# LayerNorm statistics joined on GpSimd, two units of x loaded last, and the last tile in column halves

### Which function is being tuned?

```python
def _layernorm(x, axis=-1, eps=1e-05):
    m = jnp.mean(x, axis=axis, keepdims=True)
    v = jnp.var(x, axis=axis, keepdims=True)
    return (x - m) / jnp.sqrt(v + eps)
...
    def _L0_gnn_ref(H, W, A):
        HW = jnp.einsum('bnf,fo->bno', H, W)
        A_norm = jax.nn.relu((A + A.T) * 0.5)
        D = jnp.sum(A_norm, axis=1)
        D_safe = jnp.where(D > 0, D, 1.0)
        d_inv_sqrt = jnp.where(D > 0, D_safe ** (-0.5), 0.0)
        DAD = d_inv_sqrt[:, None] * A_norm * d_inv_sqrt[None, :]
        L_norm = jnp.eye(N, dtype=H.dtype) - DAD
        out = jnp.einsum('nm,bmo->bno', L_norm, HW)
        return jax.nn.relu(out)
    h = jnp.maximum(_layernorm(x, axis=-1), 0.0)
    x = x + _L0_gnn_ref(h, L0_gnn_W, adj)
```

### What was edited?

The aggregation of the LayerNorm statistics leaves VectorE (`bn_aggr`), as do the root on ScalarE and the reciprocal on VectorE for the later units: GpSimd joins the two halves that `bn_stats` leaves and raises to the power -0.5 for all units. Six units of x instead of eight are loaded among the blocks of adj, all within the first two steps; units 6 and 7 come after adj, are normalised on ScalarE in slots 5 and 6, and their row tiles are the last in each group of products (`row_tiles`). For units 4 and 5 GpSimd does the lower split. Block (2, 2) comes before (2, 3), and the last block (3, 3) comes in two halves. The matmuls that keep TensorE busy before the maximum of the degrees wait for the mirrors on VectorE and are six, then eight, where they were seven and seven. The first products wait for the upper part of L and only after four matmuls for the lower one. Later slots are spread anew. The last tile of the result is computed, split, multiplied, scaled, added and stored in two halves of columns, and the product of the tile before it with W comes inside the last part.

The diff, cut to its core:

```diff
-DVE_MIRRORS = (1, 3)
+DVE_MIRRORS = [(1, 3), (1, 3), (1, 3), (1, 3), (1, 3), (1, 3)]
...
-LN_OPS = 7
+LN_OPS = 5
...
-LN_STEPS = (1, 3, 4, 5)
+LN_STEP = 1
...
-IDLE_TURNS = 7
+IDLE_TURNS = (6, 8)
...
+LAST_W_AT = ((0, 4), (1, 1))
 SUMS = 3
+POOL_UNITS = (4, 6)
+EARLY = 6
+LATE_H = (5, 6)
+H_LAG = 1
+EARLY_LO = {4: [4, 5]}
+DSV_AT = (9, 12)
+H_EARLY = [-8, -7, -6, -6, -5, -5]
...
-    steps = [(0, 0), (0, 1), (1, 1), (0, 2), (1, 2), (0, 3), (1, 3), (2, 3), (2, 2), (3, 3)]
...
+    steps = [(0, 0), (0, 1), (1, 1), (0, 2), (1, 2), (0, 3), (1, 3), (2, 2), (2, 3), (3, 3)]
...
-    x_step = [0, 0, 1, 1, 2, 2, 3, 4]
-    stat_slot = [-9, -9, -8, -8, -7, -7, -6, -5]
-    h_slot = [-7, -6, -5, -5, -4, -4, 0, 0]
-    h_slot += [13, 15, 18, 20, 23, 25, 28, 31]
-    h_slot += [T * 2 + 1 + 4 * k for k in range(UNITS)] + [T * 4 + 1 + 4 * k for k in range(UNITS)]
+    x_step = [0, 0, 0, 0, 1, 1]
+    stat_slot = [-10, -10, -10, -10, -9, -9, -1, 0]
+    h_slot = H_EARLY + list(LATE_H)
+    h_slot += [16, 19, 22, 25, 28, 31, 34, 38]
+    h_slot += [41, 44, 48, 51, 54, 57, 60, 63] + [69, 74, 79, 84, 89, 93, 98, 102]
     stat_slot += [max(h_slot[UNITS + k - k % LN_BATCH] - STAT_AHEAD, 0) + k % LN_BATCH for k in range(3 * UNITS)]
 
-    pair_slot = {stat_slot[u]: u // LN_BATCH for u in range(UNITS + LN_BATCH - 1, QUARTERS * UNITS, LN_BATCH)}
-    form_slot = [33 + 10 * i for i in range(HALF)]
-    first_pair_slot = [T * (PLAIN - 1) + 2, T * (PLAIN - 1) + 7]
+    pair_slot = {stat_slot[u]: u // LN_BATCH for u in range(EARLY + LN_BATCH - 1, QUARTERS * UNITS, LN_BATCH)}
+    form_slot = [33 + 21 * i // 2 for i in range(HALF)]
+    first_pair_slot = [T * (PLAIN - 1) + 5, T * (PLAIN - 1) + 9]
...
-            return x_buf(u, b0, b1) if u < UNITS else ps[:, XN_BANK, b0 * P:b1 * P]
+            return x_buf(u, b0, b1) if u < EARLY else ps[:, xn_bank(u), b0 * P:b1 * P]
+
+        def xn_bank(u):
+
+            return T_BANK if u % 2 and h_slot[u] < form_slot[0] else XN_BANK
+
+
+        row_tiles = list(range(EARLY)) + list(range(UNITS, UNITS + EARLY)) + [m for m in range(T) if m % UNITS >= EARLY]
...
-                sp.dma_start(S[:, GRP * i:GRP * (i + 1), j * WIDE:(j + 1) * WIDE],
-                             adj_v[i][:, :, j * WIDE:(j + 1) * WIDE]).then_inc(adj_in[i][j], 16)
+
+                whole = (i, j) != steps[-1]
+                for k0, done in [(0, adj_in[i][j])] if whole else [(0, adj_in[i][j]), (GRP // 2, adj_half)]:
+                    k1 = GRP if whole else k0 + GRP // 2
+                    sp.dma_start(S[:, GRP * i + k0:GRP * i + k1, j * WIDE:(j + 1) * WIDE],
+                                 adj_v[i][:, k0:k1, j * WIDE:(j + 1) * WIDE]).then_inc(done, 16)
...
-                for u in range(UNITS):
+                for u in range(EARLY):
...
-            for u in range(UNITS, 2 * UNITS):
+            for u in range(EARLY, 2 * UNITS):
...
+            b, g = tile_of(TILES - 1)
+            last_sums = sums[:, (TILES - 1) % SUMS, :].rearrange("p (i f) -> p i f", i=GRP)
+            for h in range(2):
+                rows = slice(h * GRP // 2, (h + 1) * GRP // 2)
+                sp.wait_ge(sum_ready, TILES + h)
+                sp.dma_start(out_rows[b, g][:, rows],
+                             last_sums[:, rows]).then_inc(out_half[h], 16)
             for s in range(SUMS):
...
+                mean_e, m2_e, mean_o, m2_o = (stats[:, slot:slot + LN_BATCH, :, i].rearrange("p u b -> p (u b)")
+                                              for i in (1, 2, 4, 5))
+                at = LN_OPS * k
+                pool.wait_ge(stats_ready, first + LN_BATCH)
+                if first >= EARLY + LN_RING * LN_BATCH:
+
+                    pool.wait_ge(xn2_ready, first - (LN_RING - 1) * LN_BATCH - EARLY)
+
+                nc.gpsimd.tensor_tensor(t, mean_e, mean_o, ALU.subtract).then_inc(ln_halves, 1)
+                nc.gpsimd.tensor_tensor(neg_mean, mean_e, mean_o, ALU.add).then_inc(ln_halves, 1)
+                nc.gpsimd.tensor_tensor(v, m2_e, m2_o, ALU.add).then_inc(ln_halves, 1)
+                pool.wait_ge(ln_halves, 6 * k + 1)
+                nc.gpsimd.tensor_tensor(t, t, t, ALU.mult).then_inc(ln_halves, 1)
+                pool.wait_ge(ln_halves, 6 * k + 2)
+                nc.gpsimd.tensor_scalar(neg_mean, neg_mean, -0.5, 0.0, ALU.mult, ALU.add).then_inc(ln_halves, 1)
+                pool.wait_ge(ln_halves, 6 * k + 4)
+                nc.gpsimd.tensor_scalar(t, t, 0.25 * F, EPS * F, ALU.mult, ALU.add).then_inc(ln_halves, 1)
+                pool.wait_ge(ln_halves, 6 * k + 6)
+                nc.gpsimd.tensor_tensor(v, v, t, ALU.add).then_inc(ln_v_ready, 1)
+                pool.wait_ge(ln_v_ready, k + 1)
+                nc.gpsimd.tensor_tensor(y, v, mhalf[:], ALU.pow).then_inc(ln_chain, 1)
+                pool.wait_ge(ln_chain, at + 1)
                 nc.gpsimd.tensor_tensor(t, v, y, ALU.mult).then_inc(ln_chain, 1)
-                pool.wait_ge(ln_chain, at + LN_OPS - 3)
+                pool.wait_ge(ln_chain, at + 2)
...
-                    last.then_inc(xn_ready, 1)
+                    last.then_inc(xn_raw if POOL_UNITS[0] <= u < POOL_UNITS[1] else xn_ready, 1)
+                    if not POOL_UNITS[0] <= u < POOL_UNITS[1]:
+                        continue
+                    pool.wait_ge(xn_raw, u - POOL_UNITS[0] + 1)
+                    nc.gpsimd.tensor_scalar(xn_buf(u), xn_buf(u), 0.0, None, ALU.max).then_inc(xn_ready, 1)
...
+            def split_h_lo(u):
+                pool.wait_ge(h_hi_ready, u + 1)
+                nc.gpsimd.tensor_tensor(hbuf[:, u, 1, :], xn_buf(u), hbuf[:, u, 0, :], ALU.subtract).then_inc(h_lo_pool, 1)
+
+            for u in range(0, EARLY, LN_BATCH):
                 normalise(u)
-            pool.wait_ge(d_ready, 2)
-            for g in range(2):
-                scale_rows(g)
+                for v in EARLY_LO.get(u, []):
+                    split_h_lo(v)
 
             for tau in range(SLOTS):
-                if tau - LN_STEPS[0] in pair_slot:
-                    normalise(pair_slot[tau - LN_STEPS[0]] * LN_BATCH)
-                if tau - LN_STEPS[3] in pair_slot:
-                    normalise(pair_slot[tau - LN_STEPS[3]] * LN_BATCH, 1)
+                if tau in DSV_AT:
+                    if tau == DSV_AT[0]:
+                        pool.wait_ge(d_ready, 2)
+                    scale_rows(DSV_AT.index(tau))
+                if tau - LN_STEP in pair_slot:
+                    normalise(pair_slot[tau - LN_STEP] * LN_BATCH)
...
-            def take_root(k):
-                v, t = (lnt[:, k % LN_RING, i, :] for i in (1, 3))
-                act.wait_ge(ln_v_ready, 2 * (k - UNITS // LN_BATCH) + 2)
-                nc.scalar.activation(t, v, ACT.Sqrt).then_inc(ln_root, 1)
-
...
                     split_l_hi(tau + LEAD)
-                if tau - LN_STEPS[1] in pair_slot:
-                    take_root(pair_slot[tau - LN_STEPS[1]])
                 for u in h_at.get(tau, []):
-                    if u >= UNITS:
-                        normalise(u)
+                    normalise(u)
...
-            split_g_hi(TILES - 1)
+            for h in range(2):
+                acc, cols = last_acc(h)
+                act.wait_ge(c21_ready, QUARTERS + h)
+
+                act.wait_ge(prod_done, TILES - 2)
+                nc.scalar.activation(g16[:, (TILES - 1) % 2, 0, cols], acc, ACT.Copy, scale=G_SCALE).then_inc(g_hi_ready, 1)
 
...
             def statistics(u):
                 wait_x(dve, u)
-                if u >= UNITS + LN_SLOTS:
-                    dve.wait_ge(ln_v_ready, 2 * ((u - LN_SLOTS - UNITS) // LN_BATCH + 1))
-                elif u >= LN_SLOTS:
-                    dve.wait_ge(xn_ready, u - LN_SLOTS + 1)
+                if u >= LN_SLOTS:
+
+                    dve.wait_ge(ln_v_ready, (u - LN_SLOTS) // LN_BATCH + 1)
                 for b in range(GRP):
-                    nc.vector.bn_stats(stats[:, u % 2, b, :], x_buf(u, b, b + 1)).then_inc(stats_raw, 1)
-                for b in range(GRP):
-                    dve.wait_ge(stats_raw, GRP * u + b + 1)
-                    last = nc.vector.bn_aggr(mv[:, u % LN_SLOTS, b, :], stats[:, u % 2, b, :])
+                    last = nc.vector.bn_stats(stats[:, u % LN_SLOTS, b, :], x_buf(u, b, b + 1))
                 last.then_inc(stats_ready, 1)
-
-            def invert_root(k):
-                y, t = (lnt[:, k % LN_RING, i, :] for i in (2, 3))
-                dve.wait_ge(ln_root, k - UNITS // LN_BATCH + 1)
-                nc.vector.reciprocal(y, t).then_inc(ln_inverse, 1)
...
+            def sum_last(h):
+                dve.wait_ge(part_done, PARTS + h)
+                dve.wait_ge(u_ready, QUARTERS)
+                acc, cols = last_acc(h)
+                nc.vector.tensor_tensor(acc, acc, w_u[:, cols], ALU.add).then_inc(c21_ready, 1)
+
+            def split_last_lo(h):
+                acc, cols = last_acc(h)
+                dve.wait_ge(g_hi_ready, TILES + h)
```

(187 more changed lines are left out.)

75 lines of the change are left out of this document (40 added, 35 removed).

### Where does the old version spend its time?

The page is one execution under the profiler, slowest core; times in us unless marked ns, Lnnn a source line. Parts: engine busy times, 40 slices in busy tenths (PEclk is TensorE's granted clock), DMA queues, the critical chain, the costliest instruction groups (busy, mean ns, idle before and its releaser), DMA issues.

```text
span 408.8 us, 6108 instructions
## 1 busy us (share of the span) xinstructions
PE 376.0 (92%) x2097; PEld 199.5 (49%) x2097; DVE 318.8 (78%) x744; ACT 189.1 (46%) x411; POOL 81.0 (20%) x171
## 2 busy tenths in 40 slices
PE   4547677999999999999999999999999999999993
PEld 3547672444445454545444445444544544454442
DVE  2796997999968989889898459967975796679155
ACT  1564884679987778767744114312201221112010
POOL 0089432043422413132211040400000000000000
PEclk9986998999999999999999999999999999999999
DMA  8999998202251514233335028941140122012212
GB/s 267 353 378 377 386 302 232 54 0 61 71 170 63 161 45 129 103 100 107 130 129 178 3 78 271 353 124 51 34 123 2 51 79 77 0 53 78 78 51 77
DMA packets 69535, 54.99 MB, mean 135 GB/s; under 512 B 2816, under 2 KB 58240, under 8 KB 69504
## 3 DMA queue, kind: packets, MB, share of 16 engines
q1 hardware_dynamic: 69504, 54.60, 41.9%
HBM read 39.91 MB, written 14.68 MB: 134 GB/s over the span
## 4 chain that ended last, share of the span: by engine, by line
PE 74%; DVE 12%; ACT 4%; SPq 4%; DMA 3%; issue 2%; DVEq 0%; ACTq 0%
PE ps L1091 12%; PE ps L1093 12%; PE ps L1092 12%; PE ps L1079 10%; PE ps L1081 10%; PE ps L1080 10%; SPq L382 3%; DVE S L734 3%; DMA S<-in_adj_dram 3%; DVE S L753 3%; ACT S L607 2%; PE ps L1129 2%; PE ps L1127 2%; PE ps L1128 2%; ACT ps L588 2%
## 5 line engine op out<-in xcount | busy, mean ns | idle before, releaser
L1080 PE MATMUL ps<-S,hbuf 128*128 128x512 f16 x256 | 97.0, 379 | 0.0
L1079 PE MATMUL ps<-S,hbuf 128*128 128x512 f16 x240 | 91.0, 379 | 0.3 <-DVE S L753 0.3
L1081 PE MATMUL ps<-S,hbuf 128*128 128x512 f16 x240 | 91.0, 379 | 0.0
L1091 PE MATMUL ps<-S,hbuf 128*128 128x512 f16 x160 | 60.6, 379 | 0.0
L1092 PE MATMUL ps<-S,hbuf 128*128 128x512 f16 x160 | 60.6, 379 | 0.0
L1093 PE MATMUL ps<-S,hbuf 128*128 128x512 f16 x160 | 60.6, 379 | 0.0
L646 ACT ACTIVATE g<-ps 128x512 f16<-128x512 f32 x32 | 18.7, 596 | 74.4 <-DVE ps L833 32.0
L1029 PE MATMUL ps<-ident,S 128*128 128x128 f32 x160 | 25.8, 330 | 18.2 <-issue 10.9
L607 ACT ACTIVATE S<-S,dneg 128x512 f16<-128x512 f32 x54 | 37.8, 717 | 7.9 <-DVE S L753 5.8
L588 ACT ACTIVATE ps<-hbuf,lnt 128x128 f32<-128x128 f32 x96 | 38.5, 450 | 2.9 <-DVE hbuf L726 2.8
L753 DVE SCALAR_TENSOR_TENSOR S<-S,dneg 128x512 f16<-128x512 f32 x54 | 39.1, 738 | 0.4
(11 more groups left out here) (118 smaller groups left out, 645.1 us busy)
## 6 DMA issues: line engine op xcount, KB each, us to landing
S<-in_adj_dram SPq DMA_DIRECT2D x16, 1024.0 KB, 12.3
hbuf<-in_x_dram SPq DMA_DIRECT2D x64, 128.0 KB, 3.7
sums<-in_x_dram SPq DMA_DIRECT2D x32, 256.0 KB, 2.8
out_dram<-sums SPq DMA_DIRECT2D x32, 256.0 KB, 2.3
t_forms<-work SPq DMA_DIRECT2D x24, 256.0 KB, 2.4
S<-t_forms SPq DMA_DIRECT2D x5, 1024.0 KB, 9.6
S<-t_forms SPq DMA_DIRECT2D x1, 768.0 KB, 9.8
S<-t_forms SPq DMA_DIRECT2D x1, 256.0 KB, 8.9
```

The source lines that it names most:

```text
L1079: nc.tensor.matmul(acc, h_hi, l_hi(t), start=(mt == 0), stop=False)
L1080: nc.tensor.matmul(acc, h_hi, l_lo(t), start=False, stop=False)
L1081: last = nc.tensor.matmul(acc, h_lo, l_hi(t), start=False, stop=(mt == T - 1))
L1091: nc.tensor.matmul(acc, a_hi, b_hi, start=starts, stop=False)
```

### How fast was the old version?

| what | value |
|---|---|
| time, three runs | 409.17 us median (408.69 to 410.47) |
| profiled execution: time, span | 410.6 us, 408.8 us |
| PE (TensorE) busy | 376.0 us, 92% |
| DVE (VectorE) busy | 318.8 us, 78% |
| ACT (ScalarE) busy | 189.1 us, 46% |
| POOL (GpSimd) busy | 81.0 us, 20% |
| chain that ended last, by engine | PE 74%, DVE 12%, ACT 4%, SP queue 4%, DMA 3% |
| DMA rate in the third to fifth of 40 slices (20 to 51 us) | 378, 377, 386 GB/s |
| bn_aggr (L716) of one unit in the timeline | 0.36 us |
| split_h_lo (L726) of one unit in the timeline | 0.66 us |

### What was predicted before the run?

TensorE's gapless products bound the kernel, so only front and tail could give time: 409.2 - 4.7 (front) - 1.5 (tail) = 403.0 us, range 400.6 to 406.2.

### Did it help?

Run time went down by 1.3%.

The changed kernel takes 403.85 us (median of 4 runs, 403.51 to 404.02) against 408.93 us before (408.59 to 410.47): 5.1 us less, ratio 0.9867 with a 95% interval of 0.9844 to 0.9889. The forecast was 403.0 us in a range of 400.6 to 406.2.

What follows compares the result with a forecast made beforehand.

Steps and rivals of the forecast that it cites:

- The long stretch gives nothing: Between 82 and 401 us TensorE is busy for 318.68 of 319 us at full clock, so no time comes from there.
- The blocks of adj just in time, and 1.4 us for two units of x: Front until 50.06 us: blocks of adj arrive just in time; two units of x (0.5 MB) leaving save 1.4 us.
- VectorE as the limit behind 50 us: Front after 50 us: VectorE limits up to the degree sum at 63.26; lighter work brings it to about 61, 2.4 us earlier.
- The wait of 1.47 us behind the keep-busy matmuls goes: Front, after the degree sum: the maximum's 1.47 us wait for a transpose behind keep-busy matmuls disappears.
- the 4.7 us forecast for the front: Front: products begin near 64.2 us, 5 us gained, less up to 1 us of late-unit waits; 4.7 us entered the sum.
- The first product 1 us sooner: End of the front: the first product needs only the upper split, so it starts 1 us sooner.
- The late units 6 and 7: Start of the products: up to 1 us of waits where units 6 and 7 are normalised late.
- The strongest rival: Units 6 and 7 too late for row tiles 12 to 15: 16 us lost, about 419 us; slower by over 0.5%: 0.06.
- The tail, 1.5 us: After the last part, 401.05 to 406.06 us: half-width operations cut about 1.5 us from a 5.0 us serial chain.

### Why was the prediction right, and where its terms were off?

**The main cause.** TensorE's gapless stretch of products begins earlier, and the tail behind it is shorter. With the same granted clock of 1.00, the first product starts at 67.0 us with the front of before and at 63.8 to 63.9 us with the changed front, 3.1 to 3.2 us earlier; at 0.50 it starts at 69.0 and 64.8 us, 4.2 us earlier. The largest single part of this is that two units of x no longer come between the blocks of adj: with these loads alone put back, the kernel took 405.79 us instead of 403.85, and the degree sum (the row sums of adj, from which the scale of L follows) came 1.84 us later. The halves of the last tile are the second part: with the last tile whole again the kernel took 405.32 us, 1.5 us more. A third, read from the traces alone, is that the first product follows the scale `dneg` (the inverse roots of the degrees) by 1.04 us instead of 2.12, as it needs only the upper split of L. These three give 1.9 + 1.5 + 1.1 = 4.5 of the 5.1 us.

The traces at clock 1.00 also account for the rest. The degree sum comes 2.2 us earlier, not only the 1.8 of the loads. Two later waits of TensorE on lower splits of L are gone; in the profiled execution of the kernel before they were 0.56 us, the first of them

```profile
70.71 0.39 PE L1079 MATMUL ps<-spare,hbuf 128*128 128x512 f16 x1 [0.24 <-DVE S L753]
```

and the second 0.32 us before 110.09 us. Against this, the products now pause for 0.2 us after the first four matmuls, until the first lower split is there. So the last sum behind the products begins 3.55 us earlier (at 395.53 with the changed front, at 399.75 with the front of before, less the 0.67 us of the product with W that stands ahead of it there), and with the 1.5 us of the tail this is 5.05 of the 5.1 us. The new order of the blocks, the two halves of the last block, the joining of the statistics on GpSimd and the new counts of keep-busy matmuls were not undone one by one, so what each of them adds is not shown.

| execution | clock, 63 to 64 us | degree sum | `dneg` | first product |
|---|---|---|---|---|
| kernel before, profiled | 0.50 | 63.26 | 66.88 | 69.00 |
| before with the halves alone | 1.00 | 62.82 | 64.88 | 67.00 |
| changed kernel, profiled | 0.50 | 60.65 | 62.83 | 64.80 |
| changed, last tile whole | 1.00 | 60.58 | 62.76 | 63.80 |
| changed, four keep-busy matmuls | 1.00 | 60.68 | 62.85 | 63.89 |

**The long stretch gives nothing.** The forecast was that the long stretch of products, gapless before, cannot get shorter. Right to within 0.3 us. TensorE is busy for 313.76 of 314 us after, as it was for 318.68 of 319 before. VectorE runs 606 instructions in all instead of 744, and in that stretch this shortens nothing beyond the wait of 0.32 us at 110 us.

**The blocks of adj just in time, and 1.4 us for two units of x.** The forecast was that the front waits for the blocks of adj, so that two units of x (0.5 MB) fewer between them save their transfer time, 1.4 us. The mechanism was right, the size too small: with the two units loaded among the blocks again the front was 1.8 us longer in the trace and the kernel took 1.9 us more. The estimate used the rate of the blocks, about 0.38 MB per us, but x alone moves at 297 GB/s, in packets of about 500 bytes, while the blocks move in packets of 2 KB at 387 GB/s. The Trainium skill, in "DMA: Bandwidth & Descriptors", section "Specifications", gives 512 bytes as the smallest transfer for the full rate; here all but 141 of the 2367 packets have at least 512 bytes, and they still move a quarter slower than those of 2 KB, so the measurement decides.

**VectorE as the limit behind 50 us.** The forecast was that behind 50 us VectorE sets the end of the front, so that two lower splits moved to GpSimd (1.3 us) and statistics moved forward shorten it. For the kernel before the reading was right: there VectorE is busy for 22.55 of the 22.55 us from 39.85 to 62.40. But what its lighter program is worth in the changed kernel is less certain than the forecast had it. With the two lower splits back on VectorE the kernel took 403.75 us, no different from 403.85, though in the one trace of that kernel the degree sum came 1.0 us later; with splits, statistics and loads all put back it took 406.25 us against 405.79 with the loads alone, and in the traces the adds of the last block but one came 1.03 us later. So it is worth between nothing and 1 us. In the changed kernel VectorE waits in places, 0.33 us in one execution and 1.05 us in another before the same adds, and work that fits into such a wait costs nothing. Whether the loads alone, taken out of the kernel before with its full VectorE, would have given their 1.8 us was not tested. The degree sum was forecast well (about 61, measured 60.65 us): 1.8 us by the loads, and 0.4 to 0.8 by everything else, make the 2.2 to 2.6 us measured against 2.4 forecast.

**The wait of 1.47 us behind the keep-busy matmuls goes.** In the front of before, the maximum of the degrees waited 1.47 us for a transpose behind seven matmuls that only keep TensorE busy, and the forecast took this wait off. It was true of the one execution that was profiled, and it was the mis-sized term of the front. In the kernel before with the halves alone, whose front is the same, the seven matmuls took 1.69 us instead of 3.17, the transpose of the maximum followed the maximum at once, and from degree sum to `dneg` it took 2.06 us; the changed kernel takes 2.17 us. At clock 1.00 the change gains nothing there. Between the profiled executions of the two kernels 3.62 us became 2.18, because in the changed kernel's execution the six matmuls ahead of the transpose took only 1.62 us and the clock fell behind them. So the 4.7 us forecast for the front are about what the profiled pair shows (4.2 us at the first product and 0.56 us of two later waits), and 3.2 us at the first product are what is left at the higher clock. That the profiled pair differs by 6.6 us and the medians by 5.1 fits this: the 1.56 us between the two levels in the front of before are nearly the difference. The median lies 0.85 us above the forecast of 403.0 since the front, with the later waits, gave 3.55 us at the higher clock and not 4.7. All this is read from one trace of that front at each level, so how often each level comes is not shown.

**The first product 1 us sooner.** Right at clock 1.00 (1.04 us behind `dneg` instead of 2.12), though 0.2 us of it are lost again in the wait for the first lower split. At 0.50 the gain is hidden (1.97 us), since the eight keep-busy matmuls, at 0.43 us each, are still running when the upper split is there at 63.82.

**The late units 6 and 7.** The strongest rival was that these two units come too late for the products and about 16 us are lost. It did not come: after the first product no wait of TensorE on them is in the trace. Up to 1 us was allowed for it; the sum, 4.7 of about 4.9 us, took off only a small part of this, which the forecast did not work out, and none was needed.

**The tail, 1.5 us.** Right: 1.5 us by the medians when the last tile was made whole again in the changed kernel, 1.9 us by the traces. The halves alone in the kernel before gave 0.9 us by the medians, but there the executions fell into two groups 1.1 us apart, and the median lies between them.

### What carries over to other kernels?

In a front that a stream of loads sets, what is put between the blocks delays the end by its own transfer time, at the rate of its own packets and not at that of the large ones (here 0.524 MB cost 1.83 us); loads that are needed later belong behind. Work moved off an engine gives only what does not fit into that engine's waits. Before a wait is taken from a trace into a sum, look at the granted clock of its stretch: if matmuls placed only to keep TensorE busy ran at the lower level there, the wait may belong to that execution and not to the kernel, and a second profile of the same code tells.

### What did the runs show that I had not expected?

- The same front got the clock at 0.50 in one execution and at 1.00 in another after nearly the same idle time of TensorE (2.77 and 2.58 us), and the stretch from degree sum to `dneg` took 3.62 or 2.06 us with it. The Trainium skill, in "TensorE: Matmul & The Clock Gate", section "Part 1: The HAM clock gate (the "warmup" mystery)", says that the array's clock follows how busy it has been lately and that where it changes varies from run to run; the two traces show that the level varies between executions, with 0.43 and 0.22 us from the start of one matmul of 512 columns to that of the next.
- The changed kernel also had both levels (0.50 in the profiled execution, 1.00 in two of its variants), but there it moves the first product by only 0.9 to 1.0 us (64.80 against 63.80 and 63.89).
- x alone is moved at 297 GB/s where the blocks get 387, in the same direction and by the same queue.
